# Seventeen unread 128x128 products on TensorE ahead of the first turns and of the first keys' product

## The diff under test

A helper issues products of the identity with itself into the first 128 columns of bank 7 of PSUM, which nothing reads. Fourteen stand between the wait for the identity and the first turns, three between the wait for the scaled key weights and the first product of the keys.

```diff
+
+            def unread(count):
+                for _ in range(count):
+                    nc.tensor.matmul(ps[:, 7, 0:P], ident[:], ident[:], start=True, stop=True)
+
             pe.wait_ge(ident_ready, 1)
+            unread(14)
             xT_(0)
             pe.wait_ge(dgb_ready, 1)
             pe.wait_ge(k_loaded, 16 * 2)
             nc.tensor.matmul(ps[:, 5, 0:1], wall[:, C:2 * C], dgb, start=True, stop=True).then_inc(kb_mm, 1)
             pe.wait_ge(scaled_k, 1)
+            unread(3)
             for t in range(T):
                 kT_(t)
```

## What the kernel has to compute

```python
# x: (4, 1024, 128) f32
x = x + attn(_layernorm(x))          # attn: the two lines below, with residuals
x = x + ffn(_layernorm(x))           # ffn: top-1 of 8 experts of 128x128, with residual

def delta(x, gates_w, gates_b, lr_w, lr_b, out_w, out_b):
    qkv = x @ gates_w + gates_b
    q, k, v = jnp.split(qkv, 3, axis=-1)
    lr = x @ lr_w + lr_b
    k = k / jnp.linalg.norm(k, axis=-1, keepdims=True)
    K = jnp.tril(jnp.einsum('ntc,nsc->nts', k, k), k=-1)
    A = K + jnp.eye(T, dtype=x.dtype)
    u = jax.scipy.linalg.solve_triangular(A, v, lower=True)
    score = jnp.einsum('nsk,ntk->nst', q, k)
    y = jnp.einsum('nst,ntv->nsv', score, lr * u)
    return y @ out_w + out_b
# attn: x = x + delta(layernorm(x, dn_g, dn_b), ...)
#       x = x + mlp(layernorm(x, mn_g, mn_b), ...)    # mlp: relu(x @ w1 + b1) @ w2 + b2
```

## The kernel as it stood

| | us |
|---|---|
| median of 3 runs (lowest, highest) | 200.68 (200.58, 201.55) |
| profiled execution, its own time | 201.12 |
| profiled execution, its span | 199.0 |
| PE, DVE, ACT, POOL busy in the span | 180.2, 165.0, 114.4, 63.7 |
| PE, DVE, ACT busy in 5 to 10 us | 2.62, 4.30, 2.64 |
| PE, DVE, ACT busy in 10 to 15 us | 5.00, 4.83, 2.65 |

### Its profile

One profiled execution on the slowest core, in us unless ns is written; L12 is line 12 of the kernel. 1 busy time (PEld: TensorE's weight loads), 2 busy tenths in 40 slices (PEclk: granted clock), 3 DMA queues, 4 the chain that ended last, 5 costly groups with the idle time before them and its releaser, 6 DMA issues.

```text
span 199.0 us, 4191 instructions
## 1 busy us (share of the span) xinstructions
PE 180.2 (91%) x1299; PEld 131.4 (66%) x1299; DVE 165.0 (83%) x750; ACT 114.4 (57%) x318; POOL 63.7 (32%) x79
## 2 busy tenths in 40 slices
PE   0598899999999979999999999999999999999980
PEld 0366577888897767777874776766667675657540
DVE  7896899999989963676675688898989899878985
ACT  2557787498895875566418663745455463752420
POOL 8354990000000049982014220070705143202040
PEclk9999999999999999999999999999999999999999
DMA  4982001103000030000000000010101001011011
GB/s 107 299 220 29 13 10 24 24 5 47 15 2 3 0 51 11 7 0 3 0 2 0 3 0 0 0 54 3 53 0 46 9 2 56 0 53 53 0 54 53
DMA packets 20265, 6.53 MB, mean 33 GB/s; under 512 B 9995, under 2 KB 20244, under 8 KB 20244
## 3 DMA queue, kind: packets, MB, share of 16 engines
q1 hardware_dynamic: 19668, 6.21, 13.1%
q10 hardware_dynamic: 576, 0.07, 0.2%
HBM read 3.15 MB, written 2.10 MB: 26 GB/s over the span
## 4 chain that ended last, share of the span: by engine, by line
PE 66%; DVE 14%; ACT 5%; issue 2%; DVEq 0%; ACTq 0%
PE ps L1395 26%; PE ps L1109 10%; PE ps L1303 5%; PE ps L1104 5%; PE ps L1374 4%; DVE kT_all L1027 3%; DVE xi L839 3%; PE ps L1293 3%; DVE prod L832 3%; PE ps L1287 2%; PE ps L1138 2%; PE ps L1231 2%; DVE rv L888 2%; PE ps L1218 2%; PE ps L1121 1%
## 5 line engine op out<-in xcount | busy, mean ns | idle before, releaser
L1395 PE MATMUL ps<-ewC,kT_all 128*128 128x256 f32 (+2 forms) x192 | 62.0, 455 | 0.7 <-DVE kT_all L1027 0.7
L1027 DVE COPY_PREDICATED kT_all<-mask,ps 128x256 f32<-128x256 int32 x112 | 49.2, 439 | 2.6 <-DVE mask L1013 0.3
L1395 PEld LDWEIGHTS ps<-ewC,kT_all 128*128 128x128 f32 x192 | 33.9, 190 | 16.6 <-issue 6.0
L359 POOL TENSOR_TENSOR x_all<-x_all,kT_all 128x512 f32<-128x512 f32 (+1 forms) x8 | 9.6, 1201 | 54.6 <-ACT kT_all L682 54.6
L839 DVE TENSOR_TENSOR xi<-xi,prod 128x60 f32<-128x60 f32 (+13 forms) x116 | 19.6, 207 | 0.3
L832 DVE TENSOR_TENSOR prod<-lts,xi 128x60 f32<-128x60 f32 (+13 forms) x116 | 19.3, 205 | 0.3
L353 POOL TENSOR_TENSOR x_all<-x_all,h_all 128x512 f32<-128x512 f32 (+1 forms) x9 | 10.3, 1152 | 23.3 <-DVE nb L980 14.0
L322 POOL TENSOR_SCALAR h_all<-x_all,mv,rr 128x128 f32<-128x128 f32 x18 | 14.6, 822 | 8.1 <-DVE rr L754 8.1
L1303 PE MATMUL ps<-ww,k_all 128*128 128x256 f32 (+1 forms) x72 | 16.9, 364 | 0.0
L336 POOL TENSOR_SCALAR bob<-bob 128x128 f32<-128x128 f32 x1 | 0.5, 529 | 42.5 <-DVE da_all L862 42.5
L652 ACT ACTIVATE k_all<-h_all,nb,rr 128x128 f32<-128x128 f32 x32 | 13.4, 484 | 1.0 <-DVE nb L980 0.6
(11 more groups left out here) (156 smaller groups left out, 388.2 us busy)
## 6 DMA issues: line engine op xcount, KB each, us to landing
x_all<-in_L_attn_x_dram SPq DMA_DIRECT2D x7, 256.0 KB, 5.5
out_dram<-x_all SPq DMA_DIRECT2D x7, 256.0 KB, 2.3
ew<-in_L_ffn_expert_w_dram SPq DMA_DIRECT2D x1, 512.0 KB
gd<-gg_all SPq DMA_DIRECT2D x26, 16.0 KB, 1.8
tt_all<-dT_all SPq DMA_DIRECT2D x8, 48.0 KB, 2.1
x_all<-in_L_attn_x_dram SPq DMA_DIRECT2D x2, 128.0 KB, 2.6
out_dram<-x_all SPq DMA_DIRECT2D x2, 128.0 KB, 1.8
da_all<-d_all SPq DMA_DIRECT2D x4, 48.0 KB, 2.1
```

The lines of the kernel that those rows point to most:

```text
L1027: nc.vector.copy_predicated(sel[t % 2][:, n], mask[t % 2][:, n, E - 1 - e].unsqueeze(2).broadcast_to([P, 2, F]), expert(e)).then_inc(picke ...
L1395: last = nc.tensor.matmul(dst, x1T[t % 2][:, 2 * pair + n], ewC[:, of], start=True, stop=True)
```

## A guess before measuring

TensorE and VectorE were taken to hold the chain of waits, the change acting only on TensorE's half-speed start-up. Elimination and all behind it some 0.9 us sooner, less than TensorE's own 3 us, gave 199.8 us, range 199.2 to 200.7.

## Measured

New time over old: 0.9958, so close to no change.

With the change the kernel took 200.09 us (median of 20 executions, lowest 199.78), beside 201.41 us for the kernel before on the same chip: a ratio of 0.9958, 95% interval 0.9941 to 0.9975. Timed a second time, 12 executions gave 200.06 beside 200.72 us, a ratio of 0.9962 (0.9943 to 0.9982). So the change is worth about 0.4%, some 0.8 us; the quotients of the medians are 0.9934 and 0.9967, so the direction is sure and the size is known to some 0.3 to 0.7%. Thirteen of the 56 executions of kernels with the fourteen products, and none of the 92 without them whose clock is on record, ran at a mean granted clock of 0.96 to 0.98 and a span of 201.4 to 205.9 us; ratios and rows here leave them out, but for three that the first experiment names, and with all of them counted the means are 200.81 beside 201.20 us and 200.39 beside 200.76 us.

A forecast was written before the change was run, and what follows sets the result against it.

The forecast's parts named there:

- The main cause: Start-up on TensorE: it runs at half speed, first key product 2.08 us against 1.16 later; added early work raises the clock.
- The fourteen products end between 7.3 and 8.2 us: TensorE before the first turns: products from about 1.5 us, 0.52 us each, clock rising after some 4 to 5 us of work.
- The first turns lose up to one microsecond and win 0.5 back: TensorE's first turns, which began at 7.04 us: up to one microsecond lost, 0.5 won back.
- The three further products delay the first key product by 0.3 to 0.7 us, and the copy behind it starts at 10.83 us anyway: First key product on TensorE: delayed 0.3 to 0.7 us but takes half its time; its copy cannot start before 10.83 us.
- The next products gain 0.3 and 0.92 us, the root's wait shrinks, and the end comes 0.9 us sooner: Key product at 11.93 us starts 0.3 us sooner, takes 0.92 less; VectorE's 1.57 us root wait shrinks; elimination some 0.9 sooner.
- The way to the other side: TensorE's clock stays low through the fourteen products, first turns 1.7 us late, nothing won back: 202.3 us; slower given 0.06.

The follow-up runs named there:

- the first experiment: Against the change: the fourteen unread products stay, the three before the first key product are removed; ratio 1.0047 (1.0009 to 1.0086) to the kernel before.

## Looking back

### Why the prediction was right

The forecast was a time of 199.8 us, 0.9 us less than before, with an even chance of staying within 0.5%; measured were ratios of 0.9958 and 0.9962, some 0.8 us. The main cause is the one it named. The unread work has TensorE at its fast rate when the first block reaches it: by the trace's record the clock was granted in full from 7.22 instead of 14.10 us on, the first product of the keys with themselves took 1.16 instead of 2.08 us, the second key product started 1.17 us sooner, VectorE's wait for ScalarE's root shrank from 1.57 to 0.61 us, and the elimination started at 23.04 instead of 23.96 us. Four early products with 3.4 us of idle time behind them left the first turns at 1.12 us, beside 1.08 us before, and the ratio at 1.0017, so early work as such is not enough: it has to have the fast rate there when the first turns start.

- *The fourteen products end between 7.3 and 8.2 us.* They ended at 7.61 us, but by two errors that cancelled. A slow product takes 0.44 us (6.10 us for fourteen), not 0.52 us, which had been taken from a row of only four products (in the kernel with only four unread products these also took 2.08 us); and the clock rose at 7.22 us, not at 5.5 to 6.5 us. The upper end was also summed wrong: with 0.52 us before a rise at 6.5 us and 0.29 us behind it, the fourteen end at 7.8 us. The Trainium skill, "TensorE: Matmul & The Clock Gate", section Part 1, has the array at 1.2 GHz when it has been idle and at 2.4 GHz when busy, and says that the point of the change moves from run to run. The traces agree on the change of rate and on the scatter: with the same fourteen products from 1.5 us on, full speed was granted from 6.00, 6.82, 7.22 and 7.27 us on in four profiled executions, and with the kernel before's program of TensorE from 12.61 and 14.10 us on in two.
- *The first turns lose up to one microsecond and win 0.5 back.* They began 0.41 us later and took 0.48 us less.
- *The three further products delay the first key product by 0.3 to 0.7 us, and the copy behind it starts at 10.83 us anyway.* It began 0.25 us later, and the copy started at 10.91 us.
- *The next products gain 0.3 and 0.92 us, the root's wait shrinks, and the end comes 0.9 us sooner.* The measured terms are 0.29, 0.92, 0.96 and 0.9 us.
- *The way to the other side, a clock that stays low through all fourteen products and costs 1.7 us.* In the first profile of the change the clock does stay low through nearly all of them, but fourteen slow products take 6.1 us and not 7.3, so the turns start only 0.41 us late, and the fast rate is there when they start.

The close match of these rows is in part luck. The profiled execution of the kernel before has a span of 199.0 us; 23 others of it, timed beside the change, have a median of 198.6 and a lowest of 198.0 us, and the change itself a median of 198.2 and a lowest of 198.0 us. So the change mostly makes usual what the kernel before reaches now and then, and in that timing the medians are 0.66 us apart, not 0.9. That the kernel before owes this spread to the moment at which its clock rises would fit the two times of 12.61 and 14.10 us, but is not shown.

What the prediction did not see is how easily the gain goes elsewhere. The elimination waits for ten sends, DMA transfers of key products. With the fourteen products alone TensorE and the root are as early as with the change, but a transfer of instructions that started at 21.35 us was still under way when the packets of the last send came, that send landed 3.1 instead of 1.8 us after its issue, VectorE waited 1.14 us for it, and six executions had a median of 200.88 beside 200.75 us. With the three products behind the first key product instead of ahead of it the same happened: 0.90 us of waiting, ratio 1.0011. With the change, profiled twice, the instructions came at 23.10 and 23.05 us, behind that send. So the three have no part in the clock; in these runs what goes with their place is that the instructions miss the send. The prediction had no term for this, so as far as the forecast goes it is luck that the change kept its gain. No run moved that transfer by itself: that it is what delays the send is read from the traces of two kernels. The early products bring it near: the first 16 KB transfer of instructions came at 29.3 to 30.0 us in the three profiles without them, and at 21.4 to 23.7 us in the five with four or fourteen of them. What places it within that stretch is open: the length of TensorE's program is the same in the change and in the variant with the three moved.

Nor was it shown that the gain passes by the root alone. With the kernel before and only the root moved ahead of one copy on ScalarE, the ratio was 1.0005 (0.9984 to 1.0027). The change moves the root, the products behind it and their sends together.

### What to carry to other kernels

When a kernel's first products on TensorE take twice as long as the same products later, and the engine has nothing to do for several microseconds before them, work that ends where they begin can buy the fast rate; what it is worth is read from the first wait behind them on the engine that goes on, not from the time that TensorE saves. After the start has moved, look again at the transfers that the next stage waits for: a gain of 0.9 us was lost whole to one late landing. A profile is one execution: see where its span lies among the others before its rows are taken for the kernel's. Where executions of one kernel differ by as much as the gain, repeat the timing of the change before a variant of it is judged.

### What was not expected of the hardware

- The granted clock, as the profile sums it up over a window, does not show the slow start. In the change's windows from 0 to 10 us it reads 1.00, but the trace's record of it begins only at 7.22 us, with full speed, and the same product has two durations on either side of that (line L1238 of the change, from 1.4 to 4 us and from 8.5 to 9.5 us; ns shortest, median, longest):

```profile
L1238 PE MATMUL ps<-ident x11: 421/421/579, 1.5 to 3.8; 128*128 128x128 f32 x11
...
L1238 PE MATMUL ps<-ident x6: 275/275/356, 8.5 to 9.2; 128*128 128x128 f32 x6
```

- Transfers of instructions can hold up data: beside one of 16 KB, a few packets of a 16 KB send straggled, and its reader waited 0.90 and 1.14 us in two kernels. The Trainium skill, "Runtime: NRT & Kernel Launch", section Instruction fetch mechanics, calls the cost of crossing a 16 KiB boundary, at which the next block of instructions is fetched, "mostly hidden". In these two traces it is not hidden from a transfer that it meets.
